# One-hot rows of an expert's high place: ScalarE makes them in quarters of a chunk, into four buffers in place of two

**Trace summary.** How to read it: one execution, slowest core, us unless ns; L and a number is a source line. 1 busy time by engine, 2 the same in 40 slices (tenths; PEclk the granted TensorE clock), 3 DMA queues, 4 the chain that set the end, 5 groups by cost and what they waited for, 6 DMA issues and landing times.

```text
span 1330.2 us, 23488 instructions; the slowest of 8 cores (1313.8 to 1330.2 us)
## 1 busy us (share of the span) xinstructions
PE 1120.5 (84%) x8198; PEld 932.1 (70%) x8198; DVE 1134.1 (85%) x3578; ACT 353.8 (27%) x871; POOL 914.2 (69%) x1164
## 2 busy tenths in 40 slices
PE   3478799988988799978998898979998899888587
PEld 2356677867777687867786777768786777776575
DVE  2898999998999989999999999998999897775025
ACT  1314222150415131341315031513124131500003
POOL 0036779777878778787878787877868788787100
PEclk9756988987899879998899899997998789969767
DMA  9200101010101001010101010100101010100340
GB/s 305 81 31 18 33 2 51 14 38 19 42 23 35 23 13 51 2 48 10 42 23 39 19 43 23 31 27 13 41 9 38 19 39 15 39 11 7 122 151 32
DMA packets 81430, 53.96 MB, mean 41 GB/s; under 512 B 53408, under 2 KB 78112, under 8 KB 80288
## 3 DMA queue, kind: packets, MB, share of 16 engines
q1 hardware_dynamic: 81312, 52.47, 13.7%
HBM read 41.97 MB, written 10.49 MB: 39 GB/s over the span
## 4 chain that ended last, share of the span: by engine, by line
DVE 40%; PE 32%; POOL 11%; issue 10%; ACT 5%; DMA 1%; SPq 1%; DVEq 0%; POOLq 0%; ACTq 0%
PE ps_f L1580 8%; PE ps_a L1580 8%; PE ps_h L1580 7%; PE ps_u L1580 7%; DVE ring L1557 5%; DVE t_kk L1540 4%; DVE ps_u L1546 4%; POOL zr L716 3%; POOL t_dvk L741 3%; POOL t_dvk L747 2%; PE ps_s L1580 2%; POOL zr L712 2%; DVE scores L1205 2%; DVE topi L1162 1%; DVE gh L1300 1%
## 5 line engine op out<-in xcount | busy, mean ns | idle before, releaser
L741 POOL TENSOR_TENSOR t_dvk<-ring,decay 128x384 f32<-128x384 f32 x256 | 230.4, 900 | 196.7 <-DVE ring L1557 196.6
L1580 PE MATMUL ps_u<-t_kk,cst 128*128 128x384 f32 x512 | 251.2, 576 | 103.3 <-DVE t_kk L1540 101.8
L1580 PEld LDWEIGHTS ps_f<-zr,cst 128*128 128x128 f32 x2048 | 264.3, 207 | 18.9 <-issue 4.2
L1580 PE MATMUL ps_f<-zr,cst 128*128 128x96 f32 x2048 | 267.6, 290 | 0.0
L716 POOL TENSOR_TENSOR zr<-ring,r_t 128x256 f32<-128x256 f32 x256 | 215.3, 856 | 0.0
L1546 DVE TENSOR_TENSOR ps_u<-ps_u,behind 128x384 f32<-128x384 f32 x256 | 141.8, 554 | 75.8 <-PE ps_u L1580 75.6
L1580 PEld LDWEIGHTS ps_u<-t_kk,cst 128*128 128x128 f32 x512 | 86.9, 208 | 135.8 <-DVE t_kk L1540 130.8
L747 POOL TENSOR_TENSOR t_dvk<-t_dvk,vk 128x128 f32<-128x128 f32 x256 | 160.2, 626 | 24.8 <-POOL t_dvk L741 0.9
L1580 PEld LDWEIGHTS ps_h<-xh,wdown 128*128 128x128 f32 x1024 | 133.4, 208 | 37.4 <-ACT gh L946 32.4
L1580 PE MATMUL ps_h<-xh,wdown 128*128 128x128 f32 x1024 | 139.7, 294 | 21.0 <-ACT gh L946 20.9
L1540 DVE TENSOR_TENSOR t_kk<-ring,ps_k 128x384 f32<-128x384 f32 x256 | 139.6, 545 | 3.8
(11 more groups left out here) (274 smaller groups left out, 1706.2 us busy)
## 6 DMA issues: line engine op xcount, KB each, us to landing
vk<-v_scratch SPq DMA_DIRECT2D x128, 128.0 KB
x_in<-in_x SPq DMA_DIRECT2D x16, 256.0 KB, 2.8
wdown<-in_down SPq DMA_DIRECT2D x1, 4096.0 KB, 25.0
wup<-in_up SPq DMA_DIRECT2D x1, 4096.0 KB, 36.5
zr<-kept SPq DMA_DIRECT2D x3, 1024.0 KB, 7.7
cst<-in_params SPq DMA_DIRECT2D x1, 2651.5 KB, 10.7
kept_v<-xxx SPq DMA_DIRECT2D x16, 128.0 KB, 1.9
kept<-yr SPq DMA_DIRECT2D x32, 64.0 KB, 2.0
```

The lines of the kernel that those rows point to most:

```text
L741: gp.tensor_tensor(v(t_dvk, 0, *STATE), state_after(j - 1), of_step(decay[turn.par], j), ALU.mult).then_inc(s_pd, 1)
L1580: return te.matmul(o, lhs, rhs, start=first, stop=last)
```

**Timings so far.**

| what | value |
|---|---|
| median of 3 runs | 1331.59 us (1329.18 to 1361.63) |
| profiled execution, its own time | 1331.95 us |
| its span, slowest core (core 4) | 1330.2 us |
| spans of the eight cores | 1313.8 to 1330.2 us |
| VectorE (DVE) busy | 1134.1 us, 85% |
| TensorE (PE) busy | 1120.5 us, 84% |
| GpSimd (POOL) busy | 914.2 us, 69% |
| ScalarE (ACT) busy | 353.8 us, 27% |
| chain that ended last, by engine | DVE 40%, PE 32%, POOL 11%, issue 10%, ACT 5% |
| mean granted TensorE clock, by core | 0.876 to 0.890 |

**Task.**

```python
xn = layernorm(x)                       # x: (4, 2048, 256)
# recurrent attention: r, k, v, w, a, kk by small projections of xn, 16 heads of 16 channels
for every token:
    sab = S @ kk
    S = S * exp(w) + sab * b + v * k    # one 16x16 state per head
    y = S @ r
s = (groupnorm(y) + bonus) * g @ output.T
# experts: 64 x 64 keys; 8 heads, 10 picks each
vals, best = top_k(scores1 + scores2, 10)
h = gelu(einsum(x, W_down[expert])) * softmax(vals)
f = einsum(h, W_up[expert])
out = x + s * silu(f)
```

**Change tried.** VectorE no longer makes `oh_a`. ScalarE makes it from the negated high places (`neg_hi`, one per token and pick, fp32, in place of `hi_t`): for each of four tokens an Abs of (iota - place), and over the four together one Relu of (1 - distance), which is 1 where the place matches and 0 elsewhere. `HIGH_AT` gives the slot of each of a tile's 32 quarters. There are four buffers instead of two, and in them a token's 128 columns now lie side by side, where pairs of tokens were interleaved before; `weights` reads them so and waits for the new semaphore too. The DMA scratch size is set to 8192.

```diff
+HIGH_AT = (-3, -2, -1, -1, 0, 1, 2, 3, 4, 7, 7, 9, 9, 10, 10, 12, 12, 13, 13, 14, 14, 15, 15, 16, 16, 17, 17, 18, 18, 19, 20, 20)
+HIGH_BUFFERS = 4
...
-        hi_t = sb("hi_t", P, F16, SEL)
+        neg_hi = sb("neg_hi", P, F32, SEL)
+        oh_a = [sb(f"oh_a{i}", CH * P, F16, SEL) for i in range(HIGH_BUFFERS)]
...
+            def high_quarter(u, quarter):
+                k, part = divmod(quarter, 4)
+                if quarter == 0:
+                    act.wait_ge(s_selc, u + 1)
+                if part == 0:
+                    need(act, s_s, NCH * u + k - HIGH_BUFFERS + 1)
+                for m in range(4 * part, 4 * part + 4):
+                    i = sc.activation(v(oh_a[k % HIGH_BUFFERS], m * P, (1, P), n=SEL),
+                                      v(iota_e16, 0, (2, P), n=SEL), ACT.Abs, bias=v(neg_hi, k * CH + m, (1, 1), n=SEL))
+                i.then_inc(s_far, 1)
+                act.wait_ge(s_far, 4 * NCH * u + quarter + 1)
+                o = v(oh_a[k % HIGH_BUFFERS], 4 * part * P, (1, 4 * P), n=SEL)
+                sc.activation(o, o, ACT.Relu, bias=1.0, scale=-1.0).then_inc(s_high, 1)
...
-                            sc.copy(hi_t[:, :], v(ps_s[0], 0, (1, P), n=SEL))
+                            need(act, s_high, 4 * NCH * t)
+                            sc.activation(neg_hi[:, :], v(ps_s[0], 0, (1, P), n=SEL), ACT.Copy, scale=-1.0)
...
+                        for u, q in high_at(turn, jt):
+                            high_quarter(u, q)
...
-                ve.tensor_tensor(all_places(oh_a[k % 2], P), places(P), over_places(hi_t, k, P), ALU.is_equal)
...
                 pe.wait_ge(s_oh, NCH * u + k + 1)
+                pe.wait_ge(s_high, 4 * (NCH * u + k + 1))
...
-                    lhs = v(oh_a[k % 2], (m // 2) * 2 * P + m % 2, (2, P), n=SEL)
+                    lhs = v(oh_a[k % HIGH_BUFFERS], m * P, (1, P), n=SEL)
...
+                    dynamic_dma_scratch_size=8192)
```

More of the change, by code:

```diff
@@ L303, in build @@
         w2_t = sb("w2_t", P, F16, SEL)
-        oh_a = [sb(f"oh_a{i}", CH * P, F16, SEL) for i in range(2)]
+        neg_hi = sb("neg_hi", P, F32, SEL)
+        oh_a = [sb(f"oh_a{i}", CH * P, F16, SEL) for i in range(HIGH_BUFFERS)]
         oh_e = sb("oh_e", CH * ER, F16, SEL)
@@ L419, in build @@
         s_oh = sem("s_oh")
+        s_far = sem("s_far")
+        s_high = sem("s_high")
         s_s = sem("s_s")
@@ L822, in scores_in, with high_at @@
                 sc.copy(v(scores, 512 * half, (1, 512)), tile_bank(u)[:, :]).then_inc(s_scores, 1)
+            def high_quarter(u, quarter):
[11 more added lines that the diff above has]
+                sc.activation(o, o, ACT.Relu, bias=1.0, scale=-1.0).then_inc(s_high, 1)
+            def high_at(turn, jt):
+                return [(u, q) for u, gone in ((turn.t - 1, 0), (turn.t, 1)) if u in range(tiles)
+                        for q, at in enumerate(HIGH_AT) if at == jt - JT * gone]
             for turn in turns():
@@ L2041 @@
     maps = [{"in_x": lay_out(x, core), **shared} for core in range(CORES)]
-    nc = _bacc.Bacc("TRN2", target_bir_lowering=False, num_devices=CORES)
+    nc = _bacc.Bacc("TRN2", target_bir_lowering=False, num_devices=CORES,
+                    dynamic_dma_scratch_size=8192)
     aps = [nc.dram_tensor(n, a.shape, F32, kind="ExternalInput").ap() for n, a in maps[0].items()]
```

**Effect.** Slower: a run takes 4.5% more time than it did.

The changed kernel took 1391.44 us (median of 4 runs, 1382.38 to 1397.91), beside 1330.38 us for the kernel before (median of 4 runs, 1325.70 to 1361.63). The ratio is 1.0449, with a 95% interval of 1.0373 to 1.0524: slower by 4.5%, where 1300 us was forecast.

A forecast was written before the change was run, and what follows sets the result against it. The prediction took VectorE as the first bound where the change acts, with TensorE close behind. From 1331.6 us it took 34 us for VectorE's relief and added 3 us for later ScalarE work: 1300 us, 1268 to 1330 in 8 of 10 cases.

The forecast's parts named there:

- VectorE bounds, and its relief comes through in part: Where the change acts, VectorE leads with TensorE close behind; of 102.7 us taken off VectorE, a third, 34 us, is won.
- its next bound: In the 64 relieved steps, TensorE and GpSimd limit the gain: almost nothing in one step, up to 1.6 us in another.
- ScalarE's own time: ScalarE takes on 256 quarters, estimated at 1.7 us each, about 436 us in all.
- At one or two quarters a slot it fits beside a step of some 4.3 us: ScalarE's quarters fit beside the scan's steps, though copies and gelus behind them come later at times.
- 3 us set aside for what comes later: Taken back from the gain because TensorE waits in order for ScalarE's later copies and gelus: 3 us.
- The other side: ScalarE's quarters hold up gelus and projections' copies, 3 us more in each of 16 rounds, ending at about 1340 us.

**Why the prediction was wrong.**

**VectorE bounds, and its relief comes through in part: right, a little small.** The forecast took 102.7 us off VectorE and counted on a third of it, 34 us, since TensorE stands close behind. With 240 of the 256 quarters (a quarter is the high one-hots of four tokens: four Abs and one Relu) left out, so that ScalarE's new work was nearly absent, the kernel took 1287.62 us beside 1331.63: 44.0 us. The step in slot 16 of a tile's 32 fell from 4.81 to 3.21 us, the whole length of a one-hot. The forecast looked for its next bound in TensorE and GpSimd, but VectorE fills even the shorter step (kernel after; length, then TensorE, weight loads, VectorE, ScalarE, GpSimd busy):

```profile
632.84:636.05 3.21, 2.61 (x43) 2.29 (x44) 3.21 (x8) 3.18 (x10) 2.31 (x4) 1.00 0.27 93
```

**ScalarE's own time: near.** The forecast put a quarter at 1.7 us and the sum at 436 us, from operations of the same widths in other tiles. The trace has 325.4 + 161.7 = 487.1 us for 256 quarters, 1.90 us each (their busy times overlap a little: in the timeline a quarter takes 1.84 us). "ScalarE: Activation LUTs" of the Trainium skill (section "What ACT_TABLE_LOAD costs") gives 280 ns + 0.833 ns per element for an activation whose bias is an operand, and an overlap of about 93 ns between neighbours. The estimate from that page is 387 ns for 128 elements and 1.27 us for four; the trace agrees, with a mean of 389 ns and 1.27 us.

**"At one or two quarters a slot it fits beside a step of some 4.3 us", with 3 us set aside for what comes later: this is the step that failed.** It cost 106 us (1391.44 - 1285.45). The main cause of the slower time is the place of eight quarters of 32: those of slots 7, 9, 10 and 12 stand in ScalarE's program ahead of gelus and copies for which TensorE, in order, waits with the scan's own product behind it. With those eight put into slots where ScalarE was idle, and not one operation fewer (812.1 us busy beside 812.5), the kernel took 1285.45 us in place of 1391.44. With only the pair of slot 7 taken from there it took 1346.96 us, slot 10 of a tile fell from 10.28 to 5.51 us, and the other two slow slots, 13 and 14, stayed above 8 us.

The forecast compared one or two quarters with a step of 4.3 us. By its own numbers two didn't fit: 3.4 us, and 1.4 us of ScalarE's other work in a mean step (22.86 of 72.38 us), make 4.8 us. And what decides is not the mean but the idle time of ScalarE in each slot. The kernel before showed it, in the windows of slots 8 and 9 (the same columns):

```profile
562.37:566.75 4.38, 4.38 (x37) 3.71 (x37) 4.38 (x8) 4.32 (x8) 4.24 (x6) 1.00 0.00 2
566.75:572.33 5.58, 2.69 (x20) 2.08 (x20) 5.51 (x14) 4.55 (x11) 4.15 (x6) 1.00 0.42 74
```

ScalarE was busy for 4.32 of 4.38 us, then for 4.55 of 5.58 with TensorE idle for half of the step, waiting 2.89 us for the gelu that slot 8's ScalarE work holds up. ScalarE, 27% busy over the span, already was the bound there. Two quarters ahead of it (3.7 us) made that wait 6.58 us. Quarters of slot 10 did the same to the gelu behind the decay's table load (3.17 us of wait, none in the kernel before), and those of slot 12 to the copy of the norms (3.00 us, likewise). This share by slot is read from the traces; only the pair of slot 7 was moved by itself.

**The other side was named, but too small.** The forecast's way to a slower kernel was this mechanism, with 3 us in each of 16 rounds and an end at about 1340 us (16 x 3 us on top of 1300 would be 1348). It took 116 us in slots 10 to 14 of eight tiles, 14.55 us each, and nothing like it in the second round of a tile, which has no gelus. What the forecast left out is the clock. After the wait of 6.58 us the 16 matmul instructions of the down products took 3.78 us at a granted clock of 0.50, where they take 2.0 us at 1.00. With products of constants in the three waits of a tile, the quarters unmoved, two of the three groups were back at 2.05 us and the kernel took 1343.06 us. Core by core 30.2 to 55.7 us came back, 39.5 us in the mean. The third group stayed slow, so how the 106 us split exactly between wait and clock stays open. Both come from the same eight quarters.

**The rival cause fell.** If the added load of ScalarE, the four buffers, the new layout or the wait for the new semaphore had been the price, the kernel with the eight quarters moved, which has them all, would have stayed near 1391 us. It took 1285.45 us.

**What to carry to other kernels.**

Before work goes to an engine that looks idle, lay its busy time out slot by slot, and ask of each slot what stands behind it in that engine's order and who waits for that: the engine was 27% busy, and still was the bound of one slot in 32. The place of work can weigh more than its amount: 485 us of added work cost nothing in one order and 106 us in another. If TensorE must wait, count the slower clock of the work behind the wait into its price: here 1.7 to 1.8 us for each group of down products that ran at 0.50.

**What the runs showed of the hardware.**

- **The same wait ended in either clock, in one trace of one kernel.** In the kernel before, TensorE waits 2.88 or 2.89 us for the gelu ahead of slot 10 in seven of the eight tiles. The same 16 instructions behind it took from 2.05 to 3.78 us (3.78, 2.83, 2.05, 2.05, 2.86, 3.78 and 3.38 in the order of the tiles), at a granted clock of 0.50 in the first case below and 1.00 in the second:

```profile
277.68 3.78 PE L1580 MATMUL ps_h<-xh,wdown 128*128 128x128 f32 x16 [2.88 <-ACT gh L946]
571.40 2.05 PE L1580 MATMUL ps_h<-xh,wdown 128*128 128x128 f32 x16 [2.89 <-ACT gh L946]
```

  With only the pair of slot 7 moved, the wait in that place was 2.88 us again, with 3.78 us behind it in one tile and 2.05 in another. With products of constants in the waits, 1.50 us of idle time were followed by 3.68 us. So the length of the wait alone does not tell the clock behind it; what else decides it, these runs leave open.
- **GpSimd got faster without being touched.** Its busy time fell from 914.2 to 866.8 us, and was 865.0 with 240 quarters left out. In the kernel before one operation is slow where it meets VectorE's `oh_a` (563.50 to 565.03 us), and not 5.6 us later:

```profile
563.91 1.74 POOL L712 TENSOR_TENSOR zr<-ring,k_fin 128x256 f32<-128x256 f32 x1
...
569.55 0.74 POOL L712 TENSOR_TENSOR zr<-ring,k_fin 128x256 f32<-128x256 f32 x1
```

  "SBUF — State Buffer" of the Trainium skill (section "Who interferes with whom") says that a VectorE instruction with two SBUF inputs contends with a GpSimd instruction that reads SBUF. The first row agrees: both inputs of `oh_a` lay in SBUF, and the operation beside it took 1.00 us longer. The second shows that not every such pair costs GpSimd time: it ran in 0.74 us beside VectorE's `pairs` (568.86 to 571.23 us), which has two inputs in SBUF too. This was read from the trace and not tried by itself.
